# A graph and attention layer: three bank waits in the attention passes, and the order of the last feed-forward step

## The chip, the cores and the metric

The kernel runs on one core of one Trainium2 chip. TensorE multiplies matrices into PSUM banks, VectorE and ScalarE do the elementwise work, GpSimd has a small share, and the queue of SyncE (SP) starts the transfers. Each engine runs its own instruction list in order and waits on semaphores that the others raise. The metric is the device time in microseconds (us) of the whole program, median over runs. Before the change it is 1596.37 us (three runs, 1595.91 to 1597.4).

## The reference

The layer works on 1250 nodes with 1024 features, as ten tiles of 125 rows. In short:

```python
xn = layernorm(x)
x  = x + relu(graph_conv(xn, edges) @ W + b) + mix(xn)
x  = x + ffn(layernorm(x))

# mix: linear attention, 16 heads of 64, features by random angles (m = 256)
Q, K, V = heads(xn @ wq.T), heads(xn @ wk.T), heads(xn @ wv.T)
phi(x)  = [cos(x rf^T), sin(x rf^T)] * exp(-|x|^2 / 2) / sqrt(m)
out     = (phi(Q) @ (phi(K)^T V)) / max(phi(Q) . sum phi(K), 1e-6)
mix     = out @ wo.T

# ffn: activations rounded to 8 bits by row, weights to -1, 0, 1
h   = silu(bitlinear(x, w_gate)) * bitlinear(x, w_up)      # 1024 -> 512
ffn = bitlinear(h, w_down)                                 # 512 -> 1024
```

The products of the attention are made of three products each (high part by high part, high by low, low by high), so that float32 accuracy is kept.

## The kernel before

The program runs through four stages: the node stage (layer norm, the edges, the first weight product), the attention stage, the output stage and the feed-forward stage. The change touches the second and the fourth.

**Attention.** Two heads are handled in one pass; there are 8 passes, of which the first seven are one loop and the last is written out. A pass needs projections of keys, values and queries for its two heads. Each projection is 24 products (8 slices by 3 parts) into a PSUM bank for each of three column chunks of 500, 500 and 250 nodes. Three banks (`a_psg`, in the code `gen`) take turns for this: use number `g` goes to bank `g % 3`. A bank may be written again when its reader has read it, and `free(j, g)` is the wait for that. The list `READ` names the reader of every use of a pass in order. Its last three are the copy of the third value chunk (`s_vt`, ScalarE L845), and the scaled values of the second and third chunk (`s_vl`, VectorE L980). For the first three uses of a pass (`g < 3`) TensorE therefore waits for one of these three of the pass before, and, as the kernel stands, also for all three `s_vl`.

The order of TensorE's work is written out by hand. In the key part of a pass (`K_PLAN`) it works tile by tile: the sums of keys and values (L1215, into `a_psa`), some products of the query projection of this pass (L1159), and the angles of a coming pair of key tiles (L1193, into `a_psf`). Before the first sum of tile 0 stand five products of the query projection (use 0), the angles of tile pair 1, and five more products. The sum of tile `s` waits for `s_kl`, the low part of the key features, which VectorE makes with the cast L1053 and the subtraction L1055 out of sines and cosines of ScalarE (L887, L888). The angles feed ScalarE's rounding (L876) and VectorE's remainder (L1010, L1013). In the query part (`Q_PLAN`) the keys and values of the next pass are projected beside the query angles (L1234) and the output products (L1258); "d" pieces are the division on VectorE (L1032 to L1042), "n" pieces are 20 small products for the norms of the keys (L1141), "v" pieces are the turning of the values (L1168) and their scaling on VectorE (L970 to L980), and "w" pieces split a new weight (ScalarE L817, VectorE L936). `START` is the list of the projections ahead of the first pass; it stands in the order p, p, p (values), then v, v, v.

**Feed-forward.** Ten tiles run through a software pipeline (`tiles`): a step sums the edges and normalises tile b + 2, makes gate and up of tile b + 1, and the down product and the result of tile b. The last two steps have no edges: step 10 has gate and up of tile 9 and the down product of tile 8, step 11 only the down product of tile 9. In a step TensorE does the down product (turning L1949, products L1957) ahead of gate and up (turning L1963, products L1973). ScalarE rounds h (L1738, L1741), copies both turned operands (L1743, L1747), and applies silu (L1760). VectorE clips (L1838), makes the result (L1852), h and its scale (L1882 to L1887) and the factor `dqh` (L1899), which L1852 of the next step reads. SP stores each result tile of 125 rows by 4 KB with one transfer (L1675), and waits for the last one at the end (L1681).

Of the kernel before, what the change touches and what calls it, by code (L numbers as in the profile page):

```python
# [19 lines left out]
TR = 125  # L20
NT = N // TR
KD = D // P
# [516 lines left out]
def attention_stage(nc, xt_scr, wq, wk, wv, rf, o_scr, wide, wo, early):  # L539

    with ExitStack() as ctx:  # L541
# [3 lines left out]
        def sem(name):  # L545
# [21 lines left out]
              for s in range(2)]  # L567
# [95 lines left out]
        START = [("p", 1, 0, 0, MM), ("p", 1, 1, 0, MM), ("p", 1, 2, 0, MM), ("n", 1),  # L663
                 ("p", 2, 0, 0, MM), ("p", 2, 1, 0, MM), ("p", 2, 2, 0, MM), ("v", 0), ("v", 1), ("v", 2)]

# [423 lines left out]
        def _(pe):  # L1089
            def free(j, g):  # L1090

                if j is None:
                    if g >= 3:
                        sem_, _, n = START_READ[g - 3]
                        pe.wait_ge(sem_, n + 1)
                elif g < 3:

                    sem_, per, n = READ[(g - 3) % NG]
                    pe.wait_ge(sem_, j * per + n + 1)
                    pe.wait_ge(s_vl, j * 3 + 3)  # L1100
                else:
                    sem_, per, n = (LAST_READ if is_last(j) else READ)[g - 3]

                    pe.wait_ge(sem_, j * per + per + n + 1)
# [424 lines left out]
def feed_forward_stage(nc, yl, at_scr, norm, x1_scr, gnn_b, w_gate, w_up, w_down, out, wide):  # L1529

    with ExitStack() as ctx:
# [109 lines left out]
        def _(sp):  # L1641
# [21 lines left out]
            def step(s, edges, gate_up, down, b):  # L1663
# [3 lines left out]
                if edges:  # L1667
# [4 lines left out]
                    load_x(s, nxt)  # L1672
                if down:
                    sp.wait_ge(s_o, b * 2 + 2)
                    sp.dma_start(out[bass.ds(b * TR, TR), :], o[s]).then_inc(s_st[s], 16)  # L1675

            tiles(sp, step)
            for s in range(2):
                sp.wait_ge(s_a[s], 16 * (NT // 2 + 1))
                sp.wait_ge(s_x[s], 16 * (NT // 2 + 1))  # L1680
                sp.wait_ge(s_st[s], 16 * (NT // 2 + 1))  # L1681
            sp.wait_ge(s_w[2], 16)
# [14 lines left out]
        def _(act):  # L1697
# [28 lines left out]
            def step(s, edges, gate_up, down, b):  # L1726
# [5 lines left out]
                if first:  # L1732
                    abs_sum(0)
                    abs_sum(1)
                    ternary(0)
                if down:
                    act.wait_ge(s_hv, b * H_STEPS + 4)
# [6 lines left out]
                                         ACT.Copy).then_inc(s_ht, 1)  # L1744
                if gate_up:
                    act.wait_ge(s_qtp, b + 2)
                    nc.scalar.activation(qt[:, :, 0:TR], ps_q[:, :].rearrange("p (k n) -> p k n", k=KD)[:, :, 0:TR],  # L1747
                                         ACT.Copy).then_inc(s_qt, 1)
                if second:
# [25 lines left out]
        def _(dve):  # L1775
# [32 lines left out]
            def step(s, edges, gate_up, down, b):  # L1808
# [30 lines left out]
                if edges:  # L1839
                    if not isinstance(b, int) or b >= -1:  # L1840
                        dve.wait_ge(s_lna, b * 4 + 8)
                    for m in range(2):
# [4 lines left out]
                            in1=bias[:, m * 512:(m + 1) * 512], op0=ALU.mult, op1=ALU.add))  # L1847
                if down:
                    dve.wait_ge(s_st[s], b * 8 + 16 - 8 * s)
# [5 lines left out]
                    if edges or gate_up:  # L1855
                        dve.wait_ge(s_o, b * 2 + 2)
                if edges:
                    dve.wait_ge(s_x[s], b * 8 + 32 - 8 * s)
# [37 lines left out]
                if second:  # L1896
                    operand(2)
                if gate_up:
                    hs(nc.vector.tensor_scalar(dqh[:, 0:1], hmax[:, 0:1], wsc[0:TR, 2:3], None, ALU.mult))  # L1899
                    assert kh[0] == H_STEPS - 1  # L1900
# [4 lines left out]
        def _(pe):  # L1905
# [28 lines left out]
            def step(s, edges, gate_up, down, b):  # L1934
# [5 lines left out]
                elif edges:  # L1940
# [3 lines left out]
                    edge_sums(s, b, 1)  # L1944
                if down:
                    pe.wait_ge(s_tern, 3)
# [8 lines left out]
                    for m in range(2):  # L1955
# [3 lines left out]
                        ins.then_inc(s_dn, 1)  # L1959
                if gate_up:  # L1960
                    pe.wait_ge(s_lna, b * 4 + 8)
# [9 lines left out]
                    for w, ps in ((wgt, ps_g), (wut, ps_u)):  # L1971
                        for k in range(KD):
                            ins = nc.tensor.matmul(ps, qt[:, k, 0:TR], w[:, k, :], start=(k == 0), stop=(k == KD - 1))  # L1973
                    ins.then_inc(s_gu, 1)
                if second:
                    abs_total(2)
# [68 lines left out]
```

## Time and profile before

| what | value |
|---|---|
| median of 3 runs | 1596.37 us |
| the profiled execution, its own time | 1597.61 us |
| its span, first to last instruction | 1595.8 us |
| mean granted clock of TensorE | 0.934 |
| TensorE busy | 1374.4 us, 86% of the span |
| VectorE busy | 1060.8 us, 66% |
| ScalarE busy | 715.7 us, 45% |
| VectorE in the slices of the attention (331 to 1120 us) | 4 to 9 tenths |

A row of the timeline gives start, duration, engine, line, operation, what is written and read, how many, and in brackets the idle time of the engine ahead of it and what ended that. A row of the waits gives who waited for whom, the sum, the number of times and the longest. A row of the windows gives for a stretch its length and, for each engine, busy time and number of instructions, then the granted clock of TensorE (1.00 is 2.4 GHz, 0.50 is 1.2 GHz), the busy share of the 16 transfer engines and GB/s.

### The profile page before, as it was taken

The numbers are of one execution on the slowest core, as the hardware profiler recorded it, in microseconds if no ns is written. First come the engines' busy times: TensorE is split into PE (matmuls) and PEld (weight loads), VectorE is DVE, ScalarE is ACT, GpSimd is POOL, SyncE is SP. The second block draws the span as 40 slices with busy tenths as digits, with TensorE's granted clock in tenths as the row PEclk, the third lists the DMA queues.
The fourth block names the chain that finished last, engine by engine and source line by source line (L and its number), as shares of the span: only waits on it lengthen the run. The fifth ranks groups of instructions, "written<-read, shape, count | busy, mean of one in ns | idle before, by whom it ended". The sixth has DMA issues, their size and how long they took to land. (4 is left out here: it accounts for less than half of the span.)

```text
span 1595.8 us, 27252 instructions
## 1 busy us (share of the span) xinstructions
PE 1374.4 (86%) x8980; PEld 985.1 (62%) x8981; DVE 1060.8 (66%) x1842; ACT 715.7 (45%) x1112; POOL 147.6 (9%) x257
## 2 busy tenths in 40 slices
PE   1998988978989989899898998999659996799993
PEld 1776776766656666566665666666248875566662
DVE  5777776747567495684956849568765666655553
ACT  3223232245546455465554555545610006554453
POOL 4443443410000000000000000000010000000000
PEclk9999999978999999999999999999869997899997
DMA  4212114240000010000100001001154546122211
GB/s 140 87 65 101 62 70 140 94 146 27 1 29 27 13 42 0 26 29 13 43 0 26 29 10 45 0 26 69 40 167 138 161 159 235 69 84 81 63 67 52
DMA packets 50742, 106.86 MB, mean 67 GB/s; under 512 B 16562, under 2 KB 31154, under 8 KB 50324
## 3 DMA queue, kind: packets, MB, share of 16 engines
q1 hardware_dynamic: 50708, 106.43, 19.8%
q8 instruction: 18, 0.29, 0.1%
q14 instruction: 16, 0.13, 0.0%
HBM read 74.17 MB, written 32.25 MB: 67 GB/s over the span
## 5 line engine op out<-in xcount | busy, mean ns | idle before, releaser
L1159 PE MATMUL a_psg<-a_x,a_wt 128*128 128x500 f32 (+1 forms) x1728 | 386.0, 372 | 37.3 <-DVE a_vl L980 29.9
L1159 PEld LDWEIGHTS a_psg<-a_x,a_wt 128*128 128x128 f32 x1728 | 295.8, 197 | 120.3 <-issue 69.8
L876 ACT ACTIVATE a_u<-a_psf,a_cround 125x512 f32<-125x512 f32 (+2 forms) x176 | 107.1, 642 | 120.4 <-PE a_psf L1193 83.7
L409 DVE TENSOR_SCALAR n_ohs<-n_iotas,n_edget 125x1256 bf16<-125x1256 int16 x236 | 130.5, 553 | 43.9 <-issue 29.0
L1258 PE MATMUL a_psa<-a_qf,a_kv 128*64 128x500 f32 (+1 forms) x736 | 142.0, 529 | 12.1 <-ACT a_qf L888 7.9
L1010 DVE SCALAR_TENSOR_TENSOR a_r<-a_u,a_psf 125x512 f32<-125x512 f32 (+2 forms) x176 | 110.2, 626 | 61.2 <-ACT a_u L876 61.2
L887 ACT ACTIVATE a_qf<-a_r 125x512 f32<-125x512 f32 (+2 forms) x176 | 102.6, 583 | 70.6 <-DVE a_u L1013 70.0
L496 PE MATMUL n_psa<-n_ohd,n_ohs 125*128 125x75 bf16 x2320 | 105.2, 204 | 24.8 <-DVE n_ohd L412 18.8
L1505 PE MATMUL o_pso<-a_x,o_oh 128*125 128x512 f32 x480 | 118.7, 408 | 5.5 <-DVE o_oh L1423 5.5
L888 ACT ACTIVATE a_qf<-a_u,a_cquarter 125x512 f32<-125x512 f32 (+2 forms) x176 | 117.2, 666 | 0.0
L316 ACT ACTIVATE n_sums<-n_psa 125x375 f32<-125x375 f32 x100 | 43.0, 482 | 163.0 <-PE n_psa L502 153.5
L496 PEld LDWEIGHTS n_psa<-n_ohd,n_ohs 125*128 125x128 bf16 x2320 | 91.7, 102 | 33.2 <-DVE n_ohd L412 32.0
L1505 PEld LDWEIGHTS o_pso<-a_x,o_oh 128*125 128x125 f32 x480 | 91.7, 193 | 28.5 <-issue 5.6
L1258 PEld LDWEIGHTS a_psa<-a_qf,a_kv 128*64 128x64 f32 x736 | 50.2, 140 | 85.0 <-issue 65.8
L1055 DVE TENSOR_TENSOR a_kl<-a_qf,a_kh 125x1024 fp32r<-125x1024 f32 x80 | 98.0, 1225 | 2.8
L1930 PE MATMUL f_psa<-a_x 125*125 125x512 f32 x360 | 91.1, 403 | 6.0 <-DVE f_z L1844 6.0
L412 DVE SCALAR_TENSOR_TENSOR n_ohd<-n_nodes,n_edget,n_wpart 125x75 bf16<-125x75 f32 x236 | 84.5, 358 | 8.9 <-POOL n_nodes L263 8.9
L1930 PEld LDWEIGHTS f_psa<-a_x 125*125 125x125 f32 x360 | 67.6, 189 | 23.1 <-issue 6.1
L936 DVE TENSOR_TENSOR a_wt<-a_wraw,a_wt 128x1024 fp32r<-128x1024 f32 x26 | 31.6, 1219 | 70.4 <-ACT a_wt L817 70.4
L1382 POOL MEMSET o_zero<- 1x125 bf16 x1 | 0.2, 194 | 838.8 <-POOLq L541 838.8
L477 PE MATMUL n_psy<-a_x 128*125 128x512 f32 x240 | 66.1, 423 | 11.3 <-DVE a_x L431 11.3
L1013 DVE TENSOR_SCALAR a_u<-a_r 125x512 int32<-125x512 int32 (+2 forms) x176 | 70.5, 400 | 6.1
(281 smaller groups left out, 2158.2 us busy)
## 6 DMA issues: line engine op xcount, KB each, us to landing
a_x<-at_scr SPq DMA_DIRECT2D x12, 625.0 KB, 8.8
at_scr<-n_at SPq DMA_DIRECT2D x50, 125.0 KB, 2.0
n_xin<-in_x_dram SPq DMA_DIRECT2D x12, 512.0 KB, 4.4
o_x<-in_x_dram SPq DMA_DIRECT2D x12, 512.0 KB, 4.0
a_x<-x_scr SPq DMA_DIRECT2D x12, 512.0 KB, 4.2
o_of<-o_scr SPq DMA_DIRECT2D x12, 500.0 KB, 5.9
y_scr<-n_y SPq DMA_DIRECT2D x10, 512.0 KB, 2.7
a_wraw<-in_wk_dram SPq DMA_DIRECT2D x10, 512.0 KB, 3.2
```

What stands on the lines that cost most here:

```text
L409: nc.vector.tensor_scalar(oh_s[par][:, h, :], iota_s[:, :], edge_t[:, 0, bass.ds(c, 1)], None, ALU.is_equal)
L412: nc.vector.scalar_tensor_tensor(out=oh_d[par][:, h, :].rearrange("p (m d) -> p m d", m=PARTS), in0=nodes[par][:, :, :], scalar=edge_t[:, ...
L496: ins = nc.tensor.matmul(ps_a[par][j // 5][:, (j % 5) * PARTS * WIN:(j % 5 + 1) * PARTS * WIN], oh_s[par][:, h, j * TR:j * TR + P], oh_d[p ...
L876: nc.scalar.activation(ub[n % 2][0:rows, 0:size], fea[unit(j, n) % 3][0:rows, 0:size], ACT.Identity, bias=c_round[0:rows, 0:1]).then_inc(s ...
L887: nc.scalar.activation(sin_out, rb[n % 2][0:rows, 0:size], ACT.Sin, scale=-TWO_PI)
L888: nc.scalar.activation(cos_out, ub[n % 2][0:rows, 0:size], ACT.Sin, bias=c_quarter[0:rows, 0:1], scale=-TWO_PI).then_inc(s_sc, 1)
L1010: nc.vector.scalar_tensor_tensor(out=r, in0=u, scalar=ROUND, in1=fea[unit(j, n) % 3][0:rows, 0:size], op0=ALU.subtract, op1=ALU.subtract). ...
L1055: nc.vector.tensor_tensor(kl[k][:, :, :], kf[k], kh[k][:, :, :].bitcast(F32), ALU.subtract).then_inc(s_kl, 1)
L1159: ins = nc.tensor.matmul(bank[:, 0:size], wt[:, m, pw, k, :], xa[:, px, k, o:o + size], start=(n == 0), stop=(n == MM - 1))
L1258: ins = nc.tensor.matmul(product_banks(j, c)[part][rows, 0:size], kv[:, h, f, DH * part:DH * part + DH], qf[:, h, f, 0:size], start=(f == ...
L1505: ins = nc.tensor.matmul(ps_o[2 * s + b], oh[s][:, po, k, :], wt[:, pw, k, b * 512:(b + 1) * 512], start=(a == 0 and k == 0), stop=(a == 2 ...
L1930: ins = nc.tensor.matmul(ps_a[m][:, :], pa[s][:, j, :], py[:, j, m * 512:(m + 1) * 512], start=(a == 0 and j == 0), stop=(a == 2 and j == ...
```

## The change

Five edits. In `START` the turning of the first value chunk moves ahead of the projection of the third. In `free` the wait for all three `s_vl` goes, for the first three uses of each pass. In step 10 of the feed-forward stage TensorE does gate and up of tile 9 ahead of the down product of tile 8, with ScalarE's copy of the turned operand moved ahead of the rounding of h, and VectorE's results of tile 8 moved behind h of tile 9. The result of the last tile is stored by four transfers (two column halves, each of 112 and of 13 rows), each half as soon as it is there. The final wait counts the three added transfers.

```diff
--- before.py
+++ after.py
@@ -661,7 +661,7 @@
                   [("out", 2, 0), ("d", 1, 3), ("wo", 3), ("wo", 4)],
                   [("out", 2, 1), ("d", 2, 1), ("d", 2, 2), ("d", 2, 3), ("wo", 5), ("wo", 6), ("wo", 7)]]
         START = [("p", 1, 0, 0, MM), ("p", 1, 1, 0, MM), ("p", 1, 2, 0, MM), ("n", 1),
-                 ("p", 2, 0, 0, MM), ("p", 2, 1, 0, MM), ("p", 2, 2, 0, MM), ("v", 0), ("v", 1), ("v", 2)]
+                 ("p", 2, 0, 0, MM), ("p", 2, 1, 0, MM), ("v", 0), ("p", 2, 2, 0, MM), ("v", 1), ("v", 2)]
 
         def readers(pieces):
 
@@ -1097,7 +1097,6 @@
 
                     sem_, per, n = READ[(g - 3) % NG]
                     pe.wait_ge(sem_, j * per + n + 1)
-                    pe.wait_ge(s_vl, j * 3 + 3)
                 else:
                     sem_, per, n = (LAST_READ if is_last(j) else READ)[g - 3]
 
@@ -1670,7 +1669,14 @@
                     load_a(s, nxt)
                     sp.wait_ge(s_ln, b * LN_STEPS + 2 * LN_STEPS + 3)
                     load_x(s, nxt)
-                if down:
+                if down and isinstance(b, int) and b == NT - 1:
+
+                    for m in range(2):
+                        sp.wait_ge(s_o, b * 2 + 1 + m)
+                        for lo, hi in ((0, 112), (112, TR)):
+                            sp.dma_start(out[b * TR + lo:b * TR + hi, m * 512:(m + 1) * 512],
+                                         o[s][lo:hi, m * 512:(m + 1) * 512]).then_inc(s_st[s], 16)
+                elif down:
                     sp.wait_ge(s_o, b * 2 + 2)
                     sp.dma_start(out[bass.ds(b * TR, TR), :], o[s]).then_inc(s_st[s], 16)
 
@@ -1678,7 +1684,7 @@
             for s in range(2):
                 sp.wait_ge(s_a[s], 16 * (NT // 2 + 1))
                 sp.wait_ge(s_x[s], 16 * (NT // 2 + 1))
-                sp.wait_ge(s_st[s], 16 * (NT // 2 + 1))
+                sp.wait_ge(s_st[s], 16 * (NT // 2 + 1) + (48 if s == (NT - 1) % 2 else 0))
             sp.wait_ge(s_w[2], 16)
 
         @block.gpsimd
@@ -1733,6 +1739,16 @@
                     abs_sum(0)
                     abs_sum(1)
                     ternary(0)
+
+                last = gate_up and not edges
+
+                def qt_copy():
+                    act.wait_ge(s_qtp, b + 2)
+                    nc.scalar.activation(qt[:, :, 0:TR], ps_q[:, :].rearrange("p (k n) -> p k n", k=KD)[:, :, 0:TR],
+                                         ACT.Copy).then_inc(s_qt, 1)
+
+                if last:
+                    qt_copy()
                 if down:
                     act.wait_ge(s_hv, b * H_STEPS + 4)
                     nc.scalar.activation(hr, h, ACT.Identity, bias=rnd[:, 0:1],
@@ -1742,10 +1758,8 @@
                     act.wait_ge(s_htp, b + 1)
                     nc.scalar.activation(hqt[:, :, 0:TR], ps_h[:, 0:KI * P].rearrange("p (k n) -> p k n", k=KI)[:, :, 0:TR],
                                          ACT.Copy).then_inc(s_ht, 1)
-                if gate_up:
-                    act.wait_ge(s_qtp, b + 2)
-                    nc.scalar.activation(qt[:, :, 0:TR], ps_q[:, :].rearrange("p (k n) -> p k n", k=KD)[:, :, 0:TR],
-                                         ACT.Copy).then_inc(s_qt, 1)
+                if gate_up and not last:
+                    qt_copy()
                 if second:
                     abs_sum(2)
                 if edges:
@@ -1845,7 +1859,7 @@
                             out=z[:, m * 512:(m + 1) * 512], in0=ps_a[m][:, :],
                             scalar=norm[:, b + 2, 1:2] if isinstance(b, int) else norm[:, bass.ds(b + 2, 1), 1],
                             in1=bias[:, m * 512:(m + 1) * 512], op0=ALU.mult, op1=ALU.add))
-                if down:
+                def results():
                     dve.wait_ge(s_st[s], b * 8 + 16 - 8 * s)
                     for m in range(2):
                         dve.wait_ge(s_dn, b * 2 + 1 + m)
@@ -1854,6 +1868,10 @@
                                                        op0=ALU.mult, op1=ALU.add).then_inc(s_o, 1)
                     if edges or gate_up:
                         dve.wait_ge(s_o, b * 2 + 2)
+
+                last = gate_up and not edges
+                if down and not last:
+                    results()
                 if edges:
                     dve.wait_ge(s_x[s], b * 8 + 32 - 8 * s)
                     ln(nc.vector.scalar_tensor_tensor(out=x1[s][:, :], in0=z[:, :], scalar=0.0, in1=xin[s][:, :],
@@ -1895,6 +1913,8 @@
                     assert k[0] == LN_STEPS
                 if second:
                     operand(2)
+                if last:
+                    results()
                 if gate_up:
                     hs(nc.vector.tensor_scalar(dqh[:, 0:1], hmax[:, 0:1], wsc[0:TR, 2:3], None, ALU.mult))
                     assert kh[0] == H_STEPS - 1
@@ -1942,7 +1962,7 @@
                     if second:
                         abs_total(1)
                     edge_sums(s, b, 1)
-                if down:
+                def down_product():
                     pe.wait_ge(s_tern, 3)
                     pe.wait_ge(s_ha, b * 3 + 3)
                     for k in range(KI):
@@ -1957,7 +1977,8 @@
                             ins = nc.tensor.matmul(ps_d[m], hqt[:, k, 0:TR], wdt[:, k, m * 512:(m + 1) * 512],
                                                    start=(k == 0), stop=(k == KI - 1))
                         ins.then_inc(s_dn, 1)
-                if gate_up:
+
+                def gate_up_product():
                     pe.wait_ge(s_lna, b * 4 + 8)
                     for k in range(KD):
                         ins = nc.tensor.transpose(ps_q[:, k * P:k * P + TR], q[:, k * P:(k + 1) * P],
@@ -1972,6 +1993,15 @@
                         for k in range(KD):
                             ins = nc.tensor.matmul(ps, qt[:, k, 0:TR], w[:, k, :], start=(k == 0), stop=(k == KD - 1))
                     ins.then_inc(s_gu, 1)
+
+                if gate_up and not edges:
+                    gate_up_product()
+                    down_product()
+                else:
+                    if down:
+                        down_product()
+                    if gate_up:
+                        gate_up_product()
                 if second:
                     abs_total(2)
```

## Rows read from the trace of the kernel before

**Rows 1.** Waits of TensorE over the passes, 373 to 1112 us.

```profile
PE a_psg L1159 <- DVE a_vl L980: 29.9, 7, 4.5
```

**Rows 2.** Timeline of TensorE where pass 1 begins.

```profile
469.13 0.48 PE L1168 MATMUL a_psg<-a_ident,a_vt 128*125 128x128 f32 x2
473.83 2.45 PE L1159 MATMUL a_psg<-a_x,a_wt 128*128 128x500 f32 x5 [4.22 <-DVE a_vl L980]
...
479.19 0.45 PE L1215 MATMUL a_psa<-a_kh,a_vh 125*65 125x512 f32 x1 [0.27 <-DVE a_kl L1055]
...
480.64 1.30 PE L1159 MATMUL a_psg<-a_x,a_wt 128*128 128x500 f32 x5
```

**Rows 3.** Timeline of VectorE over the same stretch.

```profile
456.54 0.69 DVE L1032 TENSOR_TENSOR a_psa<-a_psa,a_ot 128x500 f32<-128x500 f32 x1 [2.98 <-PE a_psa L1258]
...
470.14 0.68 DVE L1010 SCALAR_TENSOR_TENSOR a_r<-a_u,a_psf 125x512 f32<-125x512 f32 x1
...
473.17 0.42 DVE L980 TENSOR_TENSOR a_vl<-a_psg,a_vh 125x256 fp32r<-125x256 f32 x1
...
476.05 1.22 DVE L936 TENSOR_TENSOR a_wt<-a_wraw,a_wt 128x1024 fp32r<-128x1024 f32 x1
...
477.90 1.23 DVE L1055 TENSOR_TENSOR a_kl<-a_qf,a_kh 125x1024 fp32r<-125x1024 f32 x1
```

**Rows 4.** All waits of VectorE from 456.5 to 503 us.

```profile
DVE a_psa L1032 <- PE a_psa L1258: 3.0, 1, 3.0
```

**Rows 5.** Windows: three pass beginnings, and a stretch inside pass 2.

```profile
473.83:479.19 5.36, 5.09 (x23) 3.53 (x23) 5.26 (x7) 1.74 (x4) 0.00 (x0) 0.69 0.13 27
573.77:579.78 6.01, 6.00 (x23) 4.48 (x24) 5.87 (x8) 2.00 (x5) 0.00 (x0) 0.52 0.21 62
372.79:379.26 6.47, 6.26 (x22) 4.43 (x23) 6.11 (x9) 3.15 (x6) 0.00 (x0) 0.50 0.54 166
640.96:644.40 3.44, 3.44 (x11) 2.30 (x11) 1.44 (x3) 3.13 (x5) 0.00 (x0) 0.51 0.00 0
```

**Rows 6.** Timeline of TensorE inside passes 1 and 2.

```profile
503.14 0.44 PE L1215 MATMUL a_psa<-a_kh,a_vh 125*65 125x512 f32 x1 [0.41 <-DVE a_kl L1055]
...
537.77 2.31 PE L1141 MATMUL a_psf<-a_hsel,a_sq 128*125 128x2 f32 x20
...
637.71 2.31 PE L1141 MATMUL a_psf<-a_hsel,a_sq 128*125 128x2 f32 x20
```

**Rows 7.** Timeline ahead of pass 0 (VectorE), and a 24-product projection in pass 0.

```profile
366.72 0.19 DVE L970 CAST a_vh<-a_exp 125x20 fp32r<-125x20 f32 x1 [17.70 <-PE a_psg L1168]
...
377.89 1.23 DVE L1055 TENSOR_TENSOR a_kl<-a_qf,a_kh 125x1024 fp32r<-125x1024 f32 x1
...
460.25 3.06 PE L1159 MATMUL a_psg<-a_x,a_wt 128*128 128x250 f32 x24
```

**Rows 8.** Timeline of the last two feed-forward steps.

```profile
1565.34 1.15 ACT L1766 ACTIVATE f_q<-f_z,f_round 125x1024 bf16<-125x1024 f32 x1 [1.62 <-DVE f_z L1890]
...
1569.81 3.40 PE L1957 MATMUL f_psb<-f_wdt,f_hqt 128*125 128x512 bf16 x8 [0.68 <-ACT f_hqt L1743]
...
1576.52 1.89 PE L1973 MATMUL f_psb<-f_wut,f_qt 128*125 128x512 bf16 x8
1578.51 0.69 ACT L1760 ACTIVATE f_raw<-f_psb,f_dq 125x512 f32<-125x512 f32 x1 [3.82 <-PE f_psb L1973]
...
1582.58 0.72 ACT L1741 ACTIVATE f_hq<-f_raw,f_round 125x512 bf16<-125x512 f32 x1 [0.57 <-DVE f_raw L1838]
```

**Rows 9.** SP's waits at the end, 1585 to 1596 us.

```profile
SPq L1681 <- DMA out_dram<-f_raw: 5.7, 1, 5.7
```

**Rows 10.** Window while the last store runs.

```profile
1589.50:1594.70 5.20, 0.00 (x0) 0.00 (x0) 0.00 (x0) 0.00 (x0) 0.00 (x0) 0.50 0.29 97
```

**Rows 11.** Transfers on the page: count, KB each, median us to landing.

```profile
at_scr<-n_at SPq DMA_DIRECT2D x50, 125.0 KB, 2.0
...
y_scr<-n_y SPq DMA_DIRECT2D x10, 512.0 KB, 2.7
```

## The prediction, made before the changed kernel ran

> **What bounds the kernel now.** I read the waits of TensorE first. The one that the change names is the largest of the passes: 29.9 us in seven waits [rows 1]. The timeline shows one of them whole: the last turned values end at 469.61, TensorE stands 4.22 us until the last `a_vl` (473.59), and its next five products then take 2.45 us where the same five take 1.30 us later [rows 2]. Read so far, a pass would win 4 to 5 us. The second view is VectorE over the same stretch. It starts at 456.54 on an output product [rows 3], and its list of waits from 456.5 to 503 holds that one wait and no other [rows 4]. So from 456.54 on VectorE works through its list without a stop: division, values, remainders, a weight split at 476.05, and only then the cast and the low part of the first key features, which end at 479.13 [rows 3]. TensorE's first key sum stands at 479.19 and waited for just that [rows 2]. The 4.22 us lie in time that TensorE has to spare before 479.13; the pass goes on when VectorE is ready. At the end of the program the chain is a serial one through TensorE, ScalarE and VectorE, and a last store of 5.7 us [rows 8, 9].
>
> **The wait that goes.** Nothing is added there, one wait goes in each of eight passes. The five products move to 469.61 and, at the full clock, end at 470.9. The angles behind them need the remainder that ends at 470.82 [rows 3], so they follow at once, and with them the next five products: about 1 + 1.3 us, the end at some 473.1. All of it was work that had to be done before 479.19 anyway. What is late next is the key sum, whose operand VectorE still finishes at 479.13: on VectorE nothing moves, as it waited for nobody. ScalarE's rounding for the second pair comes earlier, which helps nothing as VectorE reaches it after 479.13. So the gain from the wait itself is 0. TensorE's idle time is not gone, it now lies in one piece from 473.1 to 479.2, 6.1 us instead of 4.2.
>
> The price is the clock. After the 4.2 us the granted clock was at its low level of 1.2 GHz. How long after the restart comes from the windows: twice (1 − 0.69) of 5.36 us is 3.3 us, and twice (1 − 0.52) of 6.01 us is 5.8 us; the beginnings of passes 1, 3, 5 and 7 are of the first kind, those of 2, 4 and 6 of the second, and that of pass 0 stayed low for all of its 6.47 us [rows 5]. Before, these low stretches lay ahead of the key sum, in spare time: in the first kind the sum still had to wait for VectorE (0.27 us, rows 2), in the second it came about 0.65 us late (6.01 against 5.36 us, rows 5). Now the restart is the key sum itself, and the low stretch lies on the work of the key part. Of 2.45 us at the low clock 1.15 us are lost (2.45 against 1.30), 47%. With the mean of both kinds, 4.55 us, that is 2.1 us. Part is won back, since VectorE sets the pace of the key part: at 503.14 TensorE waits 0.41 us for key features [rows 6], and the pass that came 0.65 us late was on time at its norms: 479.19 to 537.77 is 58.58 us, 579.78 to 637.71 is 57.93 us [rows 2, 5, 6]. So 0.65 us at least are absorbed. I take 2.15 − 0.65 = 1.5 us for each of the seven beginnings of passes 1 to 7, together **+10.5 us**. The ends: 0 (all absorbed) and 5.8 × 0.47 − 0.65 = 2.1 us each, 14.5 us.
>
> The clock can also fall inside a pass: in pass 2 it was low from 640.96 to 644.40 [rows 5], right after the 20 small products of the norms at 637.71 [rows 6], in pass 1 it was not after those at 537.77. Passes 2, 4 and 6 of the seven looped ones have such a stretch of 3.44 us; at 47% it costs 1.6 us. As the passes shift, other passes can be hit. I leave it at three (cost 0); the ends are none (−4.8) and all seven (+6.4).
>
> **The start.** The turning of the first value chunk moves ahead of 24 products of 250 columns. Such a projection lasts 3.06 us [rows 7], of which the last 0.4 us overlap what follows; I count 2.7 us. VectorE idles 17.70 us until that turning at 366.72 and then works without a real stop to the first low key part, 377.89 + 1.23 = 379.12. It starts about 2.7 us earlier, at 364.0, has done the first chunk by 366.5 and then waits some 0.7 us for the second chunk, whose turning stands behind the 24 products. The chain comes 2.0 us earlier. TensorE again restarts at a low clock there, which I let cost 1.0 of the 2.0: **−1.0 us**, between −2.0 and 0.
>
> **Step 10.** `f_q` of tile 9 is there at 1566.49, TensorE is idle since 1559, so its turning runs at 1566.55, at the low clock about 1.1 us, the copy (1.01 us) ends at 1568.7 and gate and up start there. In the trace the clock was low until about 1573 (eight products in 3.40 us against 1.89 us for eight at full clock, rows 8); until then ten of the sixteen are done, the rest takes 1.4 us: 1574.3 instead of 1578.41. Now the turning of h of tile 8 (0.4) and its copy (0.6) stand on TensorE and ScalarE ahead of silu, which starts at 1575.4 instead of 1578.51. ScalarE's rounding of tile 8 waits behind the copy, but is done before gate and up are. On VectorE the two results of tile 8 (1.6 us with their wait) now stand between h of tile 9 and the clip of its rounding, which costs 1.0 us of the 3.1. The last rounding starts at 1580.5 instead of 1582.58: **−2.1 us**, between −0.7 (the clock stays low through gate and up) and −2.8. The store of tile 8 goes out 5.7 us later (1579.7), and is done by 1585.4, when the first half of tile 9 follows.
>
> **The last store.** SP waits 5.7 us for it [rows 9]; the transfer engines are busy to 29%, at 97 GB/s [rows 10]. Afterwards only the second half of the columns is left, in a transfer of 112 rows (224 KB) and one of 13 rows (26 KB), issued one after the other at 0.3 us each. The nearest rows are 2.0 us for 125 KB and 2.7 us for 512 KB [rows 11]: 0.3 + 0.3 + 2.1 = 2.7 us in place of 0.3 + 5.7 = 6.0 us, **−3.3 us**; at worst, at the old 97 GB/s, 2.6 us for 250 KB and 1.3 us around it, −1.8 us.
>
> The Trainium skill, page "DMA: Bandwidth & Descriptors", section "Rules for kernel authors", speaks against this: two transfers to disjoint partition halves serialize on the same 16 engines, so one should not bother. By that rule the store would give 0. Another section of that page, "Why a DMA increments its semaphore by 16 and not by 1", has the number of engines as the largest divisor up to 16 of the outer dimension: 5 for 125 rows, 16 for 112. The 29% of rows 10 agrees with 5 of 16 (31%), so I weigh the first rule low.
>
> **Sum.** 10.5 + 0 − 1.0 − 2.1 − 3.3 = +4.1 us on the profiled execution's 1597.61 us, which is 1.24 us above the median shown. On the median: 1596.37 + 4.1, about **1600.5 us**.
>
> **Rivals.**
> *The low clock is hidden.* VectorE sets the key part's pace; if the low stretch after the first key sum is under 1.4 us (0.65 / 0.47), or VectorE's lead is larger than I read, the passes cost 0. Then −1.0 − 2.1 − 3.3 = −6.4: 1590.0 us, faster. For it: the 0.65 us that vanished. Against: the idle time grows from 4.2 to 6.1 us, and already 4.2 left 3.3 us or more of low clock. Chance 0.22.
> *The wait was what it seems.* If VectorE's chain came forward with TensorE, seven times 4.2 us fall: −29.9 − 6.4, 1560 us. For it only rows 1; against it rows 4. Chance 0.04.
> *Nothing is absorbed.* 7 × 2.15 = 15.1 and −6.4: 1605 us, with the longer kind throughout 7 × 2.7: 1609 us. Late angles then delay VectorE too. Chance 0.10. The Trainium skill, "TensorE: Matmul & The Clock Gate", section "HAM oscillation — how this bites in real kernels", counts half of the slowed time as lost, 7 × 2.3 = 16 us here, an estimate; the 47% agrees, but rows 6 show that some comes back.
> *The norms drop the clock in all passes.* +6.4 on the forecast: 1607 us. Rows 5 show the mechanism, nothing which passes it takes. Chance 0.09.
> *The split store gives nothing*: its two parts go one behind the other and end as late as the one transfer of 5.7 us did. +3.3 on the forecast: 1603.8 us. Against it the 29% of rows 10. Chance 0.08.
>
> **Numbers.** The forecast keeps 0.47, with a range of its own from 1596.5 (0.95 us per pass) to 1604.5 (2.1 us per pass). A measurement tells 0.2%, 3.2 us, from no change. Faster than 1593.2: 0.19 of the first rival and 0.04 of the second, 0.23. Within 0.2%: 0.17 of the forecast, 0.03 of the first rival, 0.20. Slower: 0.30 of the forecast and 0.27 of the last three, 0.57. For 8 in 10 the range runs from 1590 to 1608: below lie the second rival and half of the first, above the worst of the third and fourth.
>
> **What would show it.** Right: the 29.9 us of waits for `a_vl` gone, and in their place a wait of about 6 us of L1215 for `a_kl` in each pass; a low granted clock after the first key sum; pass length up by about 1.5 us from sum to sum; last h rounding about 2 us nearer to the last normalisation; SP's last wait under 3 us. Wrong: a first key sum that comes less than 20 us after the division at L1032 (456.54 to 479.19 now: 22.65), or key parts as long as before.

## The result, and the profile after

The changed kernel takes 1600.58 us, the median of 17 runs; 17 runs of the kernel before, on the same chips, have 1595.01 us. The ratio is 1.0037, with a 95% interval from 1.0027 to 1.0048: slower by 0.37%, about 5.9 us. Single executions spread by 3 to 5 us to either side, before and after. The profiled execution took 1600.29 us (span 1598.2 us), 2.7 us more than the one of before.

The three largest waits of TensorE over the passes, 370 to 1115 us, answer to [rows 1]:

```profile
PE a_psa L1214 <- DVE a_kl L1055: 43.0, 9, 6.0
PE a_psf L1127 <- ACT a_sq L843: 5.8, 7, 0.8
PE a_psa L1257 <- DVE a_ot L1042: 4.2, 7, 0.6
```

The 29.9 us of waits for `a_vl` are gone, and 43.0 us of waits of the key sums for the key features `a_kl` are there, 6.0 us at the longest. One of them in the timeline of TensorE, the answer to [rows 2]:

```profile
467.67 1.38 PE L1158 MATMUL a_psg<-a_x,a_wt 128*128 128x500 f32 x5
469.18 0.97 PE L1192 MATMUL a_psf<-a_bd,a_kt 64*125 64x256 f32 x12
470.08 1.40 PE L1158 MATMUL a_psg<-a_x,a_wt 128*128 128x500 f32 x5
477.50 0.69 PE L1214 MATMUL a_psa<-a_kh,a_vh 125*65 125x512 f32 x1 [6.02 <-DVE a_kl L1055]
...
480.12 2.29 PE L1158 MATMUL a_psg<-a_x,a_wt 128*128 128x500 f32 x5
482.33 1.11 PE L1192 MATMUL a_psf<-a_bd,a_kt 64*125 64x256 f32 x12
483.37 0.44 PE L1214 MATMUL a_psa<-a_kh,a_vh 125*65 125x512 f32 x1
```

The first products now run straight behind the turned values, at the full clock, and the key sum starts when VectorE is ready, at 477.50. From the division L1032 (454.86) to the end of the first low key part (476.22 + 1.23 = 477.45) are 22.59 us, as before (456.54 to 479.13, [rows 3]). From the first key sum to the second are 5.87 us, where the kernel before has 3.58. The windows show why: idle time ahead of the sum, the stretch behind it, and a stretch behind the norms, the answers to [rows 5]:

```profile
471.48:477.50 6.02, 0.00 (x1) 0.00 (x1) 5.91 (x8) 3.33 (x6) 0.00 (x0) 0.86 0.16 33
477.50:482.50 5.00, 5.00 (x13) 3.02 (x15) 4.86 (x8) 1.24 (x2) 0.00 (x0) 0.50 0.53 193
437.90:441.40 3.50, 3.50 (x11) 2.18 (x11) 1.41 (x3) 3.10 (x5) 0.00 (x0) 0.55 0.00 0
```

TensorE's clock is at 0.50 for 5 us of work behind the idle time. The third row is in pass 0, right behind its norms; there the clock is low too, while TensorE is 100% busy. In the kernel before three passes had such a stretch, here all seven looped ones have it. In the timeline of pass 1, which was free of it before [rows 6]:

```profile
537.36 2.32 PE L1140 MATMUL a_psf<-a_hsel,a_sq 128*125 128x2 f32 x20
539.53 4.42 PE L1158 MATMUL a_psg<-a_x,a_wt 128*128 128x500 f32 x12
```

The twelve products behind the norms take 4.42 us; at the full clock they take 3.0. By landmarks in the timelines, the passes before took 99.9 to 100.9 us from first key sum to first key sum. Now the first takes 101.45 and the other six 102.4 to 102.7 us.

VectorE's waits from 455 to 505 us, the answer to [rows 4], have one entry more:

```profile
DVE a_psa L1032 <- PE a_psa L1257: 3.0, 1, 3.0
DVE a_r L1010 <- ACT a_u L876: 1.0, 1, 1.0
```

VectorE now waits 0.98 us (0.65 to 0.85 us in later passes) for ScalarE's rounding of the third pair's angles, which TensorE delivered late. In the key part TensorE waits for nothing behind the first sum any more: it has become the last one there, and its last query projection (to 508.5 us) is what ScalarE's last copy of the queries (508.52) and, behind that, VectorE's copy of the sums (509.60) follow.

Ahead of pass 0, VectorE's part (the answer to [rows 7]):

```profile
362.74 0.19 DVE L970 CAST a_vh<-a_exp 125x20 fp32r<-125x20 f32 x1 [13.34 <-PE a_psg L1167]
...
374.77 1.22 DVE L1055 TENSOR_TENSOR a_kl<-a_qf,a_kh 125x1024 fp32r<-125x1024 f32 x1
```

The last steps of the feed-forward stage (the answer to [rows 8]) and the last wait of SP ([rows 9]):

```profile
1574.38 1.15 ACT L1780 ACTIVATE f_q<-f_z,f_round 125x1024 bf16<-125x1024 f32 x1 [1.62 <-DVE f_z L1908]
...
1577.70 3.67 PE L1994 MATMUL f_psb<-f_wgt,f_qt 128*125 128x512 bf16 x8 [1.10 <-ACT f_qt L1747]
...
1584.08 0.68 ACT L1774 ACTIVATE f_raw<-f_psb,f_dq 125x512 f32<-125x512 f32 x1
...
1588.84 0.72 ACT L1757 ACTIVATE f_hq<-f_raw,f_round 125x512 bf16<-125x512 f32 x1 [1.34 <-DVE f_raw L1852]
...
1594.68 0.75 DVE L1866 SCALAR_TENSOR_TENSOR f_raw<-f_psb,f_dqh,f_x 125x512 f32<-125x512 f32 x1 [0.89 <-PE f_psb L1977]
```

```profile
SPq L1687 <- DMA out_dram<-f_raw: 1.4, 1, 1.4
```

From the end of `f_q` to the last rounding of h are 13.31 us instead of 16.09, and from the end of the last result to the end of the span 2.8 us instead of 6.6.

### The profile page after: what moved, and what is told of

Its sections match the earlier page's. It is cut to its first block and busy times, and to the rows that moved or that the text cites. A ratio compares the mean times of both kernels' runs of the same rounds, so it can differ in the third digit from the quotient of the medians.

```text
span 1598.2 us, 27231 instructions
## 1 busy us (share of the span) xinstructions
PE 1373.8 (86%) x8980; PEld 985.1 (62%) x8981; DVE 1063.6 (67%) x1842; ACT 713.8 (45%) x1112; POOL 147.2 (9%) x257
## 5 line engine op out<-in xcount | busy, mean ns | idle before, releaser
L1214 PE MATMUL a_psa<-a_kh,a_vh 125*65 125x512 f32 x160 | 68.3, 427 | 43.0 <-DVE a_kl L1055 43.0
```

## The experiments

Theory: the time at the removed wait was VectorE's time, so the removal wins nothing; the longer idle time puts the low clock onto the key part, and the norms drop it once more; the start and the end of the program win back a part. Rivals stand with each run. The ratios are those to the kernel before, run beside each, whose median was between 1595 and 1598 us.

**Attention alone.** START and the removed wait, the feed-forward stage as before:

```diff
-                 ("p", 2, 0, 0, MM), ("p", 2, 1, 0, MM), ("p", 2, 2, 0, MM), ("v", 0), ("v", 1), ("v", 2)]
+                 ("p", 2, 0, 0, MM), ("p", 2, 1, 0, MM), ("v", 0), ("p", 2, 2, 0, MM), ("v", 1), ("v", 2)]
...
-                    pe.wait_ge(s_vl, j * 3 + 3)
```

> START's new order and the removed wait, feed-forward stage as before. My theory (the gap is VectorE's time, the removed wait only moves the low clock onto the key part and after the norms): the passes cost about 12 us from first key sum to first key sum (7 x 101 to 7 x 102.5), START gives about 2 back, so about +10 us, 1605 us. Rival (the passes gain nothing and lose nothing, the loss is in the feed-forward steps): within 2 us of before.

Measured: 1.0063 (1.0044 to 1.0082), 10 us slower; passes of 101.45 and then 102.5 to 102.7 us. The loss is in the passes.

**Feed-forward alone.** All edits of the fourth stage, the attention as before; of the diff, TensorE's order:

```diff
+                if gate_up and not edges:
+                    gate_up_product()
+                    down_product()
+                else:
+                    if down:
+                        down_product()
+                    if gate_up:
+                        gate_up_product()
```

> The feed-forward edits alone (order of the last gate and up, four stores), attention as before. My theory: 2.8 us from the order and 3.9 us from the stores, about -6.7 us, 1588.3 us. Rival (the late store of tile 8 or the results ahead of the last clip cost what the order gains): 0 or slower.

Measured: 0.9972 (0.9956 to 0.9988), 4.5 us faster; the 6.7 us that I expected lie just inside the interval (1.9 to 7.0 us). The trace has the two parts as in the changed kernel: 19.89 us from the end of `f_q` to the end of the last result, and a last wait of 1.4 us. With the run before it this is +10 − 4.5, the 5.9 us of the whole within the intervals.

**START alone**, with the wait kept (the first two lines of the diff above).

> START's new order alone, the wait for all values kept. My theory: VectorE's chain ahead of pass 0 starts one 250-column projection earlier (2.7 us) and loses 0.7 us of it, so the first key sum comes 2 us earlier against the norms before it and the whole is 2 us faster, 1593 us; passes about 100.6 us in the mean, as before. Rival (TensorE's wait sets the start): 0.

Measured: 0.9989 (0.9975 to 1.0004). The expected 2 us lie inside the interval, and so does 0; the time does not settle it. The traces do. From the norms ahead of pass 0 to the first key features are 27.06 us here, and 28.99 us in the two runs that keep the old START (feed-forward alone, order alone): the reordering gives 1.9 us. But here four of the seven looped passes have the low stretch behind their norms, where these two runs have three, and from the first key features of pass 0 to those of pass 7 are 705.8 instead of 704.3 us. So 1.5 of the 1.9 us are lost again.

**Order alone**, without the four stores.

> The new order of the last gate and up alone, one store of 125 rows as before. My theory: 2.8 us faster by the last rounding of h, less if the store of tile 8, which now goes out about 5.7 us later, meets the last store: -2 to -2.8 us, 1592.5 us. Rival (results of tile 8 ahead of the last clip eat the gain): within 1 us of before.

Measured: 0.9984 (0.9969 to 0.9998), 2.6 us faster. From the end of `f_q` to the end of the last result are 19.87 us (22.67 before): the order is worth 2.8 us, and the store of tile 8 holds nothing up. The last wait of SP is 5.7 us as before, and from the last result to the end of the span are 6.6 us, with the four stores 2.8: by the traces the stores have the remaining 3.8 us. By the two times it is 1.9 us, with an interval that holds 3.8 too.

**Kept warm.** The changed kernel with work in TensorE's idle time whose results nobody reads:

```diff
                         if s == 0:
+                            pe.wait_ge(s_vl, j * 3 + 2)
+                            for i in range(20):
+                                nc.tensor.matmul(gen[1][:, 0:500], wt[:, 0, 0, i % KD, :], xa[:, 0, i % KD, 0:500],
+                                                 start=True, stop=True)
                             pe.wait_ge(s_v1, j * 2 + 2)
```

> The changed kernel with 20 products of 500 columns (into a bank that nobody reads then, 5.2 us at the full clock) put into TensorE's idle time ahead of the first key sum; their results are not used. My theory (the loss is the low clock after that idle time): the key sum comes no later, the clock is at 1.00 behind it, the key part goes back from 59.6 to about 58.65 us from first key features to norms, 1.0 us for each of seven passes, and the passes lose their common length, so fewer of them get the low stretch after the norms: -7 to -13 us against the changed kernel, 1588 to 1594 us. Rival (TensorE late for another reason, VectorE slower while ScalarE runs ahead): the passes stay at 102.5 us, 1600 us.

Measured: 0.9953 (0.9936 to 0.9971), against 1.0037 without the added work. TensorE at the beginning of pass 2 (timeline), and the window of the key part behind it:

```profile
573.76 4.71 PE L1210 MATMUL a_psg<-a_x,a_wt 128*128 128x500 f32 x20
579.92 0.44 PE L1218 MATMUL a_psa<-a_kh,a_vh 125*65 125x512 f32 x1 [1.45 <-DVE a_kl L1055]
```

```profile
579.92:610.80 30.88, 29.46 (x159) 20.39 (x160) 26.12 (x37) 16.91 (x29) 0.00 (x0) 1.00 0.09 31
```

Twenty products more per pass, and the kernel is 0.8% faster than the changed one: the clock stays at 1.00 in the key part, the low stretch behind the norms falls in four passes instead of seven, and the key part is back at 58.63 to 58.69 us from first key features to norms from pass 1 on. In pass 0 the added work runs late and costs 3.4 us (62.06). The rival, that TensorE is late for another reason, falls.

**Norms interleaved.** The changed kernel with each of the ten small products behind one product of the next projection:

```diff
                         ins = nc.tensor.matmul(bank[:, 0:size], wt[:, m, pw, k, :], xa[:, px, k, o:o + size],
                                                start=(n == 0), stop=(n == MM - 1))
+                        if held and n - first < NT:
+                            small = held[0](n - first)
...
```

> The changed kernel with the ten small products for the norms of each pass put singly between the first ten products of the next projection. My theory (the clock falls because of these products in a row): no low stretch inside the query part, norms' end to next first key features 41.3 instead of 42.85 us, so 7 x 1.5 = 10.5 us less, 1590 us; the low stretch after the first key sum stays. Rival (the clock falls there for another reason, or the later norms delay the scaled values): 42.8 us as before, 1600 us or more.

Measured: 0.9937 (0.9915 to 0.9959). From norms to next first key features 40.99 to 41.01 us in each pass, no low stretch. The timeline of pass 2 shows the new order, where the list counts two matmuls for each of the ten small products (20 in the row of pass 1 above):

```profile
636.42 0.50 PE L1164 MATMUL a_psg<-a_x,a_wt 128*128 128x500 f32 x1
636.75 0.28 PE L1141 MATMUL a_psf<-a_hsel,a_sq 128*125 128x2 f32 x2
636.89 0.47 PE L1164 MATMUL a_psg<-a_x,a_wt 128*128 128x500 f32 x1
```

With this order the first norm stands 0.3 us later, so an undisturbed key part takes 58.94 us (the next experiment) and not 58.64. Here it takes 60.2 to 60.3 us in passes 2, 4 and 6 and 59.2 to 59.4 us in passes 1, 3 and 5: the loss behind the first key sum stays, at 1.3 us in every second pass and at 0.2 to 0.5 us in the others. So the gain on the changed kernel, 12.3 us from the first key features of pass 0 to those of pass 7 and 16 us by the ratios, is larger than the 10.5 us expected.

**Both.**

> Both of the two before: passes of 99.9 to 100.0 us, from 102.5, so 7 x 2.55 = 18 us less than the changed kernel, 1583 us. Rival (the two losses are one, shifted about): no better than the better of the two alone.

Measured: 0.9926 (0.9907 to 0.9946), 1583 us by the ratio on 1595. By time alone the rival would stand, as the intervals of this and of the interleaving alone overlap. By the traces it falls: from the first key features of pass 1 to those of pass 7 are 599.7 us, against 604.5 us with the interleaving alone, 604.3 us with the added work alone and 615.2 us in the changed kernel. The two losses are two, each with its own cause. Windows of two whole passes, from first key sum to first key sum:

```profile
479.32:579.28 99.96, 96.36 (x534) 64.92 (x534) 69.17 (x106) 55.52 (x94) 0.00 (x0) 1.00 0.07 22
579.28:679.22 99.94, 96.35 (x534) 64.88 (x534) 69.17 (x106) 55.51 (x94) 0.00 (x0) 1.00 0.07 22
```

At a clock of 1.00 throughout and without the wait, a pass takes 99.94 us. The fastest pass of the kernel before, with the wait, took 99.93 us; from key features to key features, its four passes without a low stretch behind the norms took 99.94 to 100.02 us. That is the value of the removed wait by itself: nothing.

**The gap filled.** If the wait wins nothing, what it opens may: real work ahead of the first key sum.

```diff
-        K_PLAN = [[("p", 0, 0, 0, 5)], [("p", 0, 0, 5, 10)], [("p", 0, 0, 10, 15)], ...
+        K_PLAN = [[("p", 0, 0, 0, 12)], [("p", 0, 0, 12, MM)], [("p", 0, 1, 0, 4)], [("p", 0, 1, 4, 8)], [("p", 0, 1, 8, 12)],
+                  [("p", 0, 1, 12, 16)], [("p", 0, 1, 16, 20)], [("p", 0, 1, 20, MM)], [("p", 0, 2, 0, 12)],
+                  [("p", 0, 2, 12, MM)], [], []]
```

> The changed kernel with the whole first query chunk (24 products) ahead of the first key sum, the second chunk in fours and the third with key tiles 6 and 7, none behind the last two. My theory: 14 products more (3.6 us) move from the key part into the idle time; VectorE sets the key part's pace up to tile 8, so only what stood behind the last key sums is won, about 2.5 us a pass, and the idle time shrinks from 6 to about 2.5 us so that the clock falls more rarely: -15 to -30 us, 1570 to 1585 us. Rival (VectorE's part for the first chunk, 0.7 us, now delays the key features, and the key part waits for VectorE throughout): the passes stay at 101 to 102.5 us.

Measured: 0.9812 (0.9791 to 0.9833), 30 us faster than the kernel before and some 36 us faster than the changed one, where I expected 15 to 30. The beginning of pass 3 in the timeline:

```profile
661.55 2.99 PE L1157 MATMUL a_psg<-a_x,a_wt 128*128 128x500 f32 x12
664.46 0.98 PE L1191 MATMUL a_psf<-a_bd,a_kt 64*125 64x256 f32 x12
665.37 2.99 PE L1157 MATMUL a_psg<-a_x,a_wt 128*128 128x500 f32 x12
671.37 0.45 PE L1213 MATMUL a_psa<-a_kh,a_vh 125*65 125x512 f32 x1 [3.00 <-DVE a_kl L1054]
```

The idle time is 3.00 us instead of 6.02, and from the first key sum to VectorE's copy of all sums (L1060) are 28.0 us instead of 31.7 to 32.1, since no projection stands behind the last key sums. Passes take 97.2 to 98.8 us. The clock did not fall more rarely, as I had thought: six of the seven looped passes have the low stretch behind the norms, and in six of the passes 1 to 7 the second key sum comes 4.8 to 4.9 us behind the first (3.35 us in pass 4, where the clock stays at 1.00).

**Filled, wait kept.**

```diff
+                    pe.wait_ge(s_vl, j * 3 + 3)
```

> The filled gap, but with the wait for all values kept in front of each pass. My theory (the removed wait wins nothing by itself but opens the gap to work): the 24 products start 4.2 us later and at a low clock, end behind the first key features and hold up the first key sum by 4 to 5 us: passes of 102 to 103 us, about 1597 us. Rival (the filling alone makes the gain, the wait does not matter): within 5 us of the filled gap without the wait, 1568 us.

Measured: 0.9917 (0.9894 to 0.9941), 13 us faster than the kernel before, 17 us slower than without the wait. The beginning of pass 2 in the timeline:

```profile
568.91 5.36 PE L1158 MATMUL a_psg<-a_x,a_wt 128*128 128x500 f32 x12 [4.23 <-DVE a_vl L979]
574.20 0.98 PE L1192 MATMUL a_psf<-a_bd,a_kt 64*125 64x256 f32 x12
575.11 3.00 PE L1158 MATMUL a_psg<-a_x,a_wt 128*128 128x500 f32 x12
577.96 0.40 PE L1214 MATMUL a_psa<-a_kh,a_vh 125*65 125x512 f32 x1
```

The direction is that of my theory: twelve products take 5.36 instead of 2.99 us behind the idle time, and the key sum follows its projection without a wait. The size is not: I expected 102 to 103 us a pass and no gain over before, and it is 99.5 to 101.3. The 13 us are for the most part not the filling's: this kernel has the new START and the feed-forward edits too, worth 1.9 and 6.6 us by their traces. What wait and filling do to the passes is read from the first key features of pass 0 to those of pass 7:

| us, pass 0 to pass 7 | wait kept | wait removed |
|---|---|---|
| gap not filled | 705.8 (START alone) | 716.6 (attention alone) |
| gap filled | 702.3 (filled, wait kept) | 689.6 (the gap filled) |

All four have the new START. Filling is worth 3.5 us with the wait and 27 us without it; removing the wait costs 11 us where the gap stays empty and wins 13 where it is filled. The rival, that the wait does not matter, falls.

**Filled and norms interleaved.**

> The kernel with the filled gap, and the norms' products interleaved as before. My theory: no low stretch after the norms, 1.85 us less from norms to key features in each of seven passes: 13 us less than with the filled gap alone, 1555 us. Rival (with shorter passes the norms no longer matter): 1568 us.

Measured: 0.9789 (0.9767 to 0.9811), beside 0.9812 without the interleaving. From norms to key features 41.0 instead of 42.85 us as expected, but the key part takes 56.2 to 56.8 instead of 55.9 (0.3 us of that, as the first norm stands later), so passes win 1.5 us or less, 8.0 us from the first key features of pass 0 to those of pass 7. By time the difference of 3.7 us lies inside the intervals: less than the 13 us expected.

**Clip first.** The changed kernel with the clip of tile 9 ahead of the results of tile 8, where ScalarE's second rounding waits for it; of the diff, VectorE's part:

```diff
                 if last:
+                    dve.wait_ge(s_ha, b * 3 + 5)
+                    last_h(nc.vector.tensor_scalar(hr, hr, ROUND + Q_MIN, ROUND + Q_MAX, ALU.max, ALU.min))
+                    kh[0] += 1
                     results()
```

> The changed kernel with the clip of tile 9 ahead of the two results of tile 8 on VectorE. My theory (the results stand on the last chain): from the end of the rounded activations of tile 9 (f_q) to the last rounding of h 1.5 us less than the 13.3 us of the changed kernel. Rival (ScalarE or TensorE ends last there): 13.3 us as before.

From the trace of a single execution (ScalarE's rounding of q, and the last rounding of h):

```profile
1571.89 1.15 ACT L1780 ACTIVATE f_q<-f_z,f_round 125x1024 bf16<-125x1024 f32 x1 [1.62 <-DVE f_z L1908]
...
1585.60 0.72 ACT L1757 ACTIVATE f_hq<-f_raw,f_round 125x512 bf16<-125x512 f32 x1 [0.57 <-DVE f_raw L1918]
```

From 1573.04 to 1585.60 are 12.56 us, 0.75 less than in the changed kernel. The results do stand on the last chain, with half of the 1.5 us that I expected.

**All.** The gap with eight products more, norms interleaved, clip first. Against the filled gap, the plan changes so:

```diff
-        K_PLAN = [[("p", 0, 0, 0, 12)], [("p", 0, 0, 12, MM)], [("p", 0, 1, 0, 4)], ...
+        K_PLAN = [[("p", 0, 0, 0, 12)], [("p", 0, 0, 12, MM), ("p", 0, 1, 0, 8)], [("p", 0, 1, 8, 11)], ...
```

> Filled gap with 8 products of the second chunk more ahead of the first key sum (2.1 of the remaining 2.9 us), norms interleaved, clip first. My theory: no low stretch left at a pass's beginning either, the key part 26.6 instead of 28.0 us from first key sum to the copy: passes of 95.5 us, 10 us less than the filled gap with interleaved norms, about 1545 us. Rival (VectorE bounds the pass, TensorE's clock does not matter any more): within 3 us of that kernel.

Measured: 0.9781 (0.9758 to 0.9803), the same as 0.9789. A whole pass in one window, and all of VectorE's waits from 552.5 to 603 us:

```profile
573.01:670.19 97.18, 92.25 (x515) 61.10 (x515) 69.16 (x106) 55.55 (x94) 0.00 (x0) 1.00 0.07 23
```

```profile
DVE a_vt L1060 <- PE a_psa L1224: 1.4, 1, 1.4
```

My theory falls here, the rival holds. The low clock is gone, yet from first key sum to copy it is still 28.0 us. VectorE waits for nobody in 50 us but 1.4 us at the end of the key part, so it bounds this stretch. TensorE's clock hardly matters in it: the filled gap alone, whose second key sum came up to 1.8 us later, had 28.0 us too. This kernel and the filled one with interleaved norms, some 2.1% faster than the kernel before the change, are the fastest of the study.

## Why the prediction was right, and where it was not

The sum was right: 1600.5 us forecast, 1600.58 us measured, slower as forecast. That the two agree to 0.1 us is luck. The forecast was +4.1 us on a median of three runs, 1596.37 us; the 17 runs have +5.6 us on 1595.01. And its terms were not all right; errors of both signs met, the largest of them a term put at 0 that came out at +6.2. The table has them by landmarks of the two traces.

| term | forecast, us | measured, us | from |
|---|---|---|---|
| the removed wait itself | 0 | 0 | 22.59 us from L1032 to key features, before and after; 99.94 us a pass at full clock |
| low clock on the key part, seven passes | +10.5 | +7.3 | key features to norms 59.7 against 58.64 us in passes 1 to 6, and 1.0 us in pass 7 |
| norms | 0 | +6.2 | seven instead of three passes, 42.85 against 41.31 us |
| start | −1.0 | −3.5 | norms ahead of pass 0 to first key features, 27.07 against 30.56 us |
| order of step 10 | −2.1 | −2.8 | `f_q` to last rounding, 13.31 against 16.09 us |
| last store | −3.3 | −3.8 | last result to end of span, 2.8 against 6.6 us |
| sum | +4.1 | +3.4 | the profiled executions differ by 2.7, the medians of 17 runs by 5.6 |

*What bounds the pass*: right. That VectorE had no wait in [rows 4] meant that nothing that TensorE did earlier ahead of the first key sum could win by itself, whatever TensorE's list of waits said; the kernel that is kept warm and has its norms interleaved shows it directly.

*The low clock*: the place and the cause were right, as the kept-warm kernel shows. The term was too large by 3.2 us. TensorE lost 1.9 to 2.3 us up to the second key sum (5.87 against 3.58 in pass 1), and I had 2.15. The step that was mis-sized is what the key part absorbs: I took the 0.65 us that had been seen to vanish as if it were all, where it was a lower bound; of 1.9 to 2.3 us, 0.9 to 1.3 came through.

*The norms*: this step failed. I let three passes stay three, though no row said which passes are hit, and gave "all seven" a chance of 0.09. All seven it was, here and with the attention alone, where passes from the second on have nearly one length, 102.4 to 102.7 us; the rival's price of +6.4 us was right, 6.2 measured. That the tiny products in a row bring the low stretch is shown by the interleaving. What decides which passes are hit stays open. In the kernel before, two lengths alternate, and three of seven passes are hit; one may think that passes of equal length meet the same clock, but in the filled gap one pass was spared behind three of equal length (98.7 us).

*The start*: the reordering gave 1.9 us (START alone against the runs with the old START), where I had worked out 2.0. I had let the clock take 1.0 of it, and it took nothing there (30.82 us from first key sum to copy, 30.81 before). The other 1.6 us are no work of the change: the profiled execution of the kernel before ran at the low clock behind the norms that stand ahead of pass 0, this one did not. Neither did the two runs with the old START (28.99 us against 30.56), while the one with interleaved norms, which leaves these first norms in a row, did (28.62 us against 27.06). Without this chance the terms sum to +5.0 us. The window 350.5 to 354.5 us of before and after:

```profile
350.50:354.50 4.00, 4.00 (x14) 3.28 (x14) 0.00 (x0) 0.28 (x1) 0.00 (x0) 0.57 0.00 0
```

```profile
350.50:354.50 4.00, 4.00 (x23) 3.45 (x23) 0.00 (x0) 0.28 (x1) 0.00 (x0) 1.00 0.00 0
```

*Step 10 and the store*: right in their parts. Gate and up started 2.2 us behind `f_q` and ended 7.8 us behind it, both as worked out; silu came 0.36 us earlier than worked out, and the results on VectorE cost 0.75 us by experiment where I had 1.0; together these are most of the 0.7 us that the order won beyond the forecast. For the store, the worst case of the forecast was mis-added: 2.6 + 1.3 = 3.9 us in place of 6.0 is −2.1, not −1.8. The last wait went from 5.7 to 1.4 us, and while the last two parts run, the transfer engines are much busier than in [rows 10]:

```profile
1596.25:1597.25 1.00, 0.00 (x0) 0.00 (x0) 0.00 (x0) 0.00 (x0) 0.00 (x0) 1.00 0.84 254
```

They move 254 GB/s at a share of 0.84 of the 16 engines, where the single store of 125 rows had 97 GB/s at 0.29. No run takes the split by rows and the split by columns apart; halves of the columns alone, at the old rate, would still need 2.6 us for 250 KB, an estimate from [rows 10]. The Trainium skill's rule against two transfers to disjoint partition halves ("DMA: Bandwidth & Descriptors", "Rules for kernel authors"), which takes both halves to use all 16 engines, does not carry over to this store of 125 rows. The measured shares agree with the section "Why a DMA increments its semaphore by 16 and not by 1" of that page of the Trainium skill, by which (the largest divisor up to 16) 112 rows use 16 engines and 125 rows 5.

The rivals: "the wait was what it seems" is excluded by the passes, "the split store gives nothing" by the 1.4 us. "The low clock is hidden" holds for half of it only. "Nothing is absorbed" has a true part that I named and did not put into the sum: late angles delayed VectorE by 0.65 to 1.0 us a pass. It did not lengthen the pass by itself, as TensorE, without a wait from the first key sum on, ended the key part. "The norms drop the clock in all passes" came true.

## What to carry to other kernels

A long wait in the list of the busiest engine is worth nothing by itself when the engine that it waits for has no wait of its own up to the point where both meet again; read the other engine's waits over that stretch before you price the removal. Taking such a wait away can make the idle time longer and put TensorE's slow restart onto work that counts; fill the opened gap with work from where TensorE ends last, which here made the same edit, the removal of the wait, worth 17 us. And look for a low clock where TensorE is fully busy with tiny products.

## What the runs showed of the hardware that was not expected

Ten products of two columns in a row, 2.3 us in all and shown as 100% busy, can be followed by a stretch at the low clock (4.42 us for twelve products that take 3.0 at the full clock, 1.5 us lost); put singly between products of 500 columns they had no such stretch in any of the 28 looped passes of four kernels (40.99 to 41.01 us from norms to key features each time). With the norms in a row, 20 of 21 looped passes of the changed kernel, the attention alone and the filled gap were hit, four of seven with START alone and in the kernel kept warm, three of seven in the kernel before. The same code is hit in one pass and spared in another.

Work that nobody needs made the changed kernel faster: 20 products per pass in the idle time, 38 us of TensorE's time in all at 0.24 us each, took the ratio from 1.0037 to 0.9953.
